# Attention masks added by VectorE together with the maximum, instead of by a product on the tensor engine

## The chip, the core and the metric

The kernel runs on one core of a Trainium2 chip. The core has a tensor engine (PE, and PEld for its weight loads), VectorE (DVE), ScalarE (ACT), GpSimd (POOL) and SyncE (SP), which run side by side and wait for each other by semaphores. Matrix products go to PSUM, here eight banks of 128 x 512 fp32; all other data is in SBUF. The metric is the device time of one execution in microseconds.

## The reference

The input is 4 images of 128 channels x 16 x 16. Four layers follow each other: a group norm with full attention over the 256 positions; a group norm with a squeeze-and-expand convolution; a token layer with sliding-window attention (8 heads of 16, window 64) and a quantized feed-forward part; and a token layer with causal attention and eight experts of which each token takes two. The change touches the two attention parts of the token layers. Cut to that:

```python
# layer 2: sliding window of 64 keys, 8 heads
scores = einsum('bhnqd,bhnkd->bhnqk', qb, k2) / sqrt(D)
scores = where(valid, scores, -1e30)      # valid: q - 64 < k <= q
attn = softmax(scores, axis=-1)
# layer 3: causal
scores = tril(einsum('biph,biqh->biqp', k, q)) - 1e10 * (1 - mask)
attn = softmax(scores / sqrt(D_HEAD), axis=-1)
```

After `reshape` the token layers of the reference see sequences of 256 tokens (one for each image).

## The kernel before, in words

Each engine has its own program, written out by hand as a list of calls (`scores(0, 1, 2)`, `largest(0, 0, 1)`, `exps(...)`); the order of these calls is the order of the work. `a` is the attention layer (0 the window or band layer, 1 the causal one), `n` the image, `u` the unit. The 256 tokens of an image are two query tiles of 128. A unit is one PSUM bank of scores: either four heads for query tile 0 with 128 keys each, or two heads for query tile 1 with 256 keys each (in the band layer only keys 64 to 255 are looked at, 192). An image has 6 units a layer (`SCORE_BANKS`, two of the first kind and four of the second), so there are 48 units in all. Images go in pairs, (0, 1) and (2, 3), and each image of a pair has four banks of its own (`lane`). The 48 units therefore fall into four stages, one for each layer and pair, 12 units each.

A unit goes through these steps:

- `scores` (tensor engine, L951 to L978): two products, with the upper and the lower part of the queries (`q_hi`, `q_lo`, L972), then a third, which adds the mask: an identity matrix in bf16 times a table of 0 and -1e30 in bf16, accumulated into the same bank (L978). In the causal layer it covers only the upper 128 keys of query tile 1. It waits for the exponentials of unit u-2, which used the same bank.
- `largest` (VectorE, L1512): one `tensor_reduce` over the whole bank gives the negated maximum of each row and head.
- `exps` (ScalarE, L627): for each head one exponential out of the bank, with the maximum as bias, and its sum by the accumulator, which a second instruction reads out.
- `turn_probs` (L996), the copy of the transposed probabilities by ScalarE (L583) or VectorE (L1570), and `mix` (L1021), the product with the values.

VectorE's list has other work between the maxima: token norms (L1463, L1468, L1474), `add_bias` and `quantize` (L1574, L1605 to L1607), `lower_queries` (L1488), `normalize` (L1591), `add_attention` (L1597). The tensor engine waits for these at `turn`, `product` and `project_out`.

The constants are packed into one array with 128 rows (`WIDTHS`) and loaded in three pieces: up to `wq`, from `wq` to `aq` (L333), and from `aq` on (L334), where the masks are.

Of the kernel before, what the change touches and what calls it, by code (L numbers as in the profile page):

```python
# [5 lines left out]
ALU = mybir.AluOpType  # L6
ACT = mybir.ActivationFunctionType
AX = mybir.AxisListType
F32 = mybir.dt.float32
BF16 = mybir.dt.bfloat16  # L10
# [6 lines left out]
T = HH * WW  # L17
TT = T // 128
NT = B * TT
HEADS, HD = 8, 16  # L20
# [10 lines left out]
RING = 4  # L31
PIECES = 4
NEG = -1e30
ROUND = 1.5 * 2.0 ** 23


WIDTHS = dict(
    group=128, vecs=8, wq=128, wk=128, wv=128, ident=128, wp=128, squeeze=96, conv=3 * 128,
    aq=256, ak=256, av=128, ao=128, ident_bf=64, band0=64, band1=128, fw=128, fb=256, mean=128,
    cq=256, ck=256, cv=128, co=128, causal0=64, causal1=128, headmask=8, halves=2, router=8,  # L40
    iota=8, b1=E * HC, b2=E,
)
AT = {}
# [11 lines left out]
def build(nc, x, packed, w1, w2, routes, out):  # L55
    with ExitStack() as ctx:
# [3 lines left out]
        def sb(name, shape, dt=F32, scope=ctx):  # L60
            return scope.enter_context(nc.sbuf_tensor(name, shape, dt))

        def each(name, shape, dt=F32, n=B, scope=ctx):
            return [sb(f"{name}{i}", shape, dt, scope) for i in range(n)]
# [4 lines left out]
        def sems(name, n=B):  # L69
            return [sem(f"{name}{i}") for i in range(n)]  # L70
# [7 lines left out]
        lane = [bank[4 * (n % 2):][:4] for n in range(B)]  # L78
# [9 lines left out]
        def const(name, lo=0, hi=None):  # L88
            return pk[:, AT[name] + lo:AT[name] + (WIDTHS[name] if hi is None else hi)]

        def vec(i):
            return pk[:, AT["vecs"] + i:AT["vecs"] + i + 1]

        ident = const("ident")
        ident_bf = const("ident_bf").bitcast(BF16)
        neghalf = sb("neghalf", [128, B])
        idle_work = sb("idle_work", [128, 512], BF16)
        bq_scaled = sb("bq_scaled", [128, 1])
# [22 lines left out]
        negmax = each("negmax", [128, 2, HEADS])  # L121
        sums = each("sums", [128, 2, HEADS])
# [41 lines left out]
        q = each("q", [128, T], scope=first_memory)  # L164
        k = each("k", [128, T], scope=first_memory)
        first_memory.close()

        kM = each("kM", [128, HEADS, T], F32R, n=2, scope=attention_memory)
# [3 lines left out]
        q_hi = each("q_hi", [128, 2, T], F32R, n=2, scope=attention_memory)  # L172
        q_lo = each("q_lo", [128, 2, T], F32R, n=2, scope=attention_memory)
# [49 lines left out]
        s_full, max_ready, exp_done, pT_full, pT_ready = (  # L223
            sems(n) for n in ("s_full", "max_ready", "exp_done", "pT_full", "pT_ready"))
# [14 lines left out]
        y_full, yc_ready, acc_ready = sem("y_full"), sem("yc_ready"), sem("acc_ready")  # L239

        A_WQ, A_WK, A_WV, A_WO = ([const(f"{layer}{n}") for layer in "ac"] for n in "qkvo")
        A_MASK = [[const(f"{kind}{i}").bitcast(BF16) for i in range(TT)] for kind in ("band", "causal")]

# [43 lines left out]
        def unit_query(u):  # L289
            return SCORE_BANKS[u][0]  # L290

        def unit_heads(n, u):

            query, heads = SCORE_BANKS[u]
            return [h ^ (2 * (n % 2)) for h in heads] if query == 1 else list(heads)
# [7 lines left out]
        def unit_keys(a, u):  # L303

            return slice(BAND_FROM if (a, unit_query(u)) == (0, 1) else 0, unit_width(u))

        def unit_width(u):

            return (unit_query(u) + 1) * 128

        def row(h):

            return HP * (h % HG) + HD * (h // HG)
# [260 lines left out]
        def _(act):  # L574
# [41 lines left out]
            def exps(a, n, u):  # L616
                act.wait_ge(max_ready[n], a * UNITS + u + 1)
                if u >= 2:

                    act.wait_ge(pT_full[n], a * UNITS + u - 1)  # L620
                if a == 0 and u < 3 and unit_query(u) == 1:

                    act.wait_ge(unseen_zeroed[n], 1)
                width, keys = unit_width(u), unit_keys(a, u)
                for i, h in enumerate(unit_heads(n, u)):
                    of = slice(i * width + keys.start, i * width + keys.stop)
                    last = nc.scalar.activation(  # L627
                        prob_of(n, u)[:, of], lane[n][u % 2][:, of], ACT.Exp,
                        bias=negmax[n][:, unit_query(u), h:h + 1], accum_out=sums[n][:, unit_query(u), row(h) // HD:row(h) // HD + 1])
                last.then_inc(exp_done[n], 1)  # L630

            def probs_turned(a, n, u):
# [247 lines left out]
        def _(pe):  # L880
            mm = nc.tensor.matmul
# [69 lines left out]
            def scores(a, n, u):  # L951
                if u == 0:
                    pe.wait_ge(q_lo_ready[n % 2], passed(a, n) + 1)
                if u == 0:
                    pe.wait_ge(kM_ready[n % 2], passed(a, n) + 1)
                if u == 1:

                    pe.wait_ge(kM_more_ready[n % 2], passed(a, n) + 1)
                if u == SECOND_HALF:
                    pe.wait_ge(kM2_ready[n % 2], HG * 16 * (passed(a, n) + 1))  # L960
                if u == 1:
                    pe.wait_ge(av_ready[n % 2], passed(a, n) + 1)
                if u >= 2:

                    pe.wait_ge(exp_done[n], a * UNITS + u - 1)
                width = unit_width(u)
                i, heads = unit_query(u), unit_heads(n, u)
                keys = unit_keys(a, u)
                dst = lane[n][u % 2][:, :].rearrange("q (h k) -> q h k", k=width)
                g = heads[0] // HG  # L970
                for part in (q_hi, q_lo):
                    mm(dst[:, :, keys], part[n % 2][:, g, i * 128:(i + 1) * 128],  # L972
                       kM[n % 2][:, heads[0]:heads[-1] + 1, keys],
                       start=(part is q_hi), stop=False, skip_group_check=True)
                seen = slice(128, T) if (a, i) == (1, 1) else keys
                dst = dst[:, :, seen]
                mask = A_MASK[a][i][:, seen].unsqueeze(1).to_broadcast(list(dst.shape))
                mm(dst, ident_bf, mask, start=False, stop=True, skip_group_check=True).then_inc(s_full[n], 1)  # L978

            def turn_probs(a, n, u):  # L980
                p = passed(a, n)
# [430 lines left out]
        def _(dve):  # L1412
            V = nc.vector
# [94 lines left out]

            def largest(a, n, u):
                dve.wait_ge(s_full[n], a * UNITS + u + 1)  # L1510
                heads = unit_heads(n, u)
                V.tensor_reduce(negmax[n][:, unit_query(u), heads[0]:heads[-1] + 1],  # L1512
                                lane[n][u % 2][:, :].rearrange("q (h k) -> q h k", h=len(heads))[:, :, unit_keys(a, u)],
                                AX.X, ALU.max, negate=True).then_inc(max_ready[n], 1)

            def best_experts(h):

# [83 lines left out]
            def quantize(n):  # L1601
# [3 lines left out]
                step(V.tensor_scalar(z[:, :, :], y[:, :, :], -1.0, 1.0, ALU.max, ALU.min))  # L1605
                step(V.tensor_scalar(z[:, :, :], z[:, :, :], 7.0, ROUND, ALU.mult, ALU.add))
                V.tensor_scalar(z[:, :, :], z[:, :, :], ROUND, 1.0 / 7.0,  # L1607
                                ALU.subtract, ALU.mult).then_inc(quantized[n % 2], 1)
# [409 lines left out]
```

## Time and profile before

| | us |
|---|---|
| median of 3 runs | 235.13 (234.49 to 237.38) |
| profiled execution | 234.18 |
| its span | 232.4 |

| engine | busy us | share of the span |
|---|---|---|
| PE | 222.7 | 96% |
| DVE | 200.0 | 86% |
| ACT | 165.2 | 71% |
| POOL | 84.3 | 36% |

The span runs from the first to the last instruction. The attention of the token layers lies between 43 and about 137 us, the experts behind it. The ends of matrix products are modelled, so a busy PE is not one at its peak. Where an instruction begins before the one ahead of it on its engine has ended, the busy time counts the overlap once.

### The profile page before, as it was taken

The numbers are of one execution on the slowest core, as the hardware profiler recorded it, in microseconds if no ns is written. First come the engines' busy times: TensorE is split into PE (matmuls) and PEld (weight loads), VectorE is DVE, ScalarE is ACT, GpSimd is POOL, SyncE is SP. The second block draws the span as 40 slices with busy tenths as digits, with TensorE's granted clock in tenths as the row PEclk, the third lists the DMA queues.
The fourth block names the chain that finished last, engine by engine and source line by source line (L and its number), as shares of the span: only waits on it lengthen the run. The fifth ranks groups of instructions, "written<-read, shape, count | busy, mean of one in ns | idle before, by whom it ended". The sixth has DMA issues, their size and how long they took to land.

```text
span 232.4 us, 4627 instructions
## 1 busy us (share of the span) xinstructions
PE 222.7 (96%) x1493; PEld 172.4 (74%) x1494; DVE 200.0 (86%) x504; ACT 165.2 (71%) x490; POOL 84.3 (36%) x149
## 2 busy tenths in 40 slices
PE   7899898899999999999999999999999999999995
PEld 2697567677776687666866678888888888888885
DVE  4679878986888988999798979999999994999886
ACT  2366355699849986999869999567658766666660
POOL 8201315158965862376515859823000000000000
PEclk9999999999999999999999999999999999999999
DMA  6920000100331201030000324212110005412001
GB/s 176 359 72 4 0 0 0 47 3 5 101 113 19 88 0 42 6 93 1 25 23 1 93 62 129 87 48 45 45 47 0 3 0 159 116 68 70 0 1 45
DMA packets 10999, 12.76 MB, mean 55 GB/s; under 512 B 1232, under 2 KB 7632, under 8 KB 10848
## 3 DMA queue, kind: packets, MB, share of 16 engines
q1 hardware_dynamic: 10544, 12.21, 17.6%
q10 hardware_dynamic: 432, 0.27, 0.4%
q8 instruction: 12, 0.20, 0.3%
q14 instruction: 11, 0.09, 0.1%
HBM read 10.87 MB, written 0.56 MB: 49 GB/s over the span
## 4 chain that ended last, share of the span: by engine, by line
PE 79%; ACT 11%; DVE 4%; DMA 3%; issue 2%; SPq 1%; POOL 0%; ACTq 0%; DVEq 0%
PE bank L996 7%; PE bank L972 7%; PE bank L1084 6%; PE bank L1072 6%; PE bank L1087 6%; PE bank L1085 6%; PE bank L1073 6%; PE bank L1074 6%; ACT early_prob L627 5%; PE bank L1021 5%; PE bank L928 3%; PE bank L939 3%; DMA pk<-packed 3%; PE bank L978 3%; ACT probT L583 2%
## 5 line engine op out<-in xcount | busy, mean ns | idle before, releaser
L657 ACT ACTIVATE hb<-bank,pk 128x512 f32<-128x512 f32 x64 | 43.0, 701 | 21.1 <-PE bank L1074 21.0
L1562 DVE TENSOR_TENSOR hlo<-hb,hhi 128x512 fp32r<-128x512 f32 x64 | 45.1, 727 | 3.2 <-ACT hhi L660 2.1
L627 ACT ACTIVATE prob<-bank,negmax 128x192 f32<-128x192 f32 (+1 forms) x64 | 29.2, 501 | 7.9 <-DVE negmax L1512 7.9
L1512 DVE TENSOR_REDUCE negmax<-bank 128x2 f32<-128x384 f32 (+2 forms) x48 | 29.7, 636 | 3.4 <-PE bank L978 3.0
L473 POOL TENSOR_TENSOR w_lo<-w_raw,w_hi 128x256 fp32r<-128x256 f32 x32 | 25.4, 794 | 2.6
L1084 PE MATMUL bank<-hhi,w_hi 128*128 128x512 f32 (+2 forms) x68 | 25.9, 381 | 0.0
L1087 PE MATMUL bank<-hlo,w_hi 128*128 128x512 f32 (+2 forms) x68 | 25.8, 379 | 0.0
L1085 PE MATMUL bank<-hhi,w_lo 128*128 128x512 f32 (+2 forms) x68 | 25.8, 379 | 0.0
L1072 PE MATMUL bank<-xhi,w_hi 128*128 128x512 f32 x64 | 25.4, 397 | 0.0
L583 ACT ACTIVATE probT<-bank 128x512 f32<-128x512 f32 x38 | 23.1, 646 | 3.3 <-PE bank L996 1.5
L1073 PE MATMUL bank<-xlo,w_hi 128*128 128x512 f32 x64 | 24.9, 390 | 0.0
L1074 PE MATMUL bank<-xhi,w_lo 128*128 128x512 f32 x64 | 24.9, 389 | 0.0
L972 PE MATMUL bank<-kM,q_hi 128*128 128x512 f32 (+1 forms) x48 | 22.6, 470 | 1.5 <-DVE kM L1498 0.9
L627 ACT ACTIVATE early_prob<-bank,negmax 128x128 f32<-128x128 f32 x64 | 23.3, 421 | 0.1
L660 ACT ACTIVATE hhi<-bank,pk 128x512 fp32r<-128x512 f32 x32 | 22.4, 700 | 0.0
L418 POOL TENSOR_TENSOR rstd<-mv,neghalf 128x2 f32<-128x2 f32 x16 | 11.5, 725 | 28.4 <-DVE mv L1468 28.4
L996 PE MATMUL bank<-pk,prob 128*128 128x128 f32 x128 | 19.1, 277 | 0.4 <-ACT prob L627 0.4
L972 PE MATMUL bank<-kM,q_lo 128*128 128x512 f32 (+1 forms) x48 | 18.1, 376 | 0.0
L471 POOL CAST w_hi<-w_raw 128x256 fp32r<-128x256 f32 x32 | 14.5, 453 | 8.8 <-DVE ht L1474 4.6
L996 PEld LDWEIGHTS bank<-pk,prob 128*128 128x128 f32 x128 | 14.7, 141 | 3.3 <-issue 1.6
L627 ACT ACTIVATION_READ_ACCUMULATOR prob<-bank,negmax 128x1 f32 x64 | 16.7, 261 | 0.0
L627 ACT ACTIVATION_READ_ACCUMULATOR early_prob<-bank,negmax 128x1 f32 x64 | 16.7, 262 | 0.0
(161 smaller groups left out, 510.6 us busy)
## 6 DMA issues: line engine op xcount, KB each, us to landing
w_raw<-w SPq DMA_DIRECT2D x16, 256.0 KB, 3.2
comb_b<-routes SPq DMA_DIRECT2D x16, 256.0 KB, 3.3
pk<-packed SPq DMA_DIRECT2D x1, 1281.0 KB, 8.6
kM<-k_parts SPq DMA_DIRECT2D x32, 32.0 KB, 1.9
pk<-packed SPq DMA_DIRECT2D x1, 560.0 KB, 5.9
xs<-x SPq DMA_DIRECT2D x3, 128.0 KB, 2.7
out<-acc SPq DMA_DIRECT2D x3, 128.0 KB, 1.7
xs<-x ACTq DMA_DIRECT2D x1, 128.0 KB, 2.9
```

What stands on the lines that cost most here:

```text
L627: last = nc.scalar.activation(prob_of(n, u)[:, of], lane[n][u % 2][:, of], ACT.Exp, bias=negmax[n][:, unit_query(u), h:h + 1], accum_out=s ...
L657: nc.scalar.activation(hb[blk % 2][:, j, :], h_bank[j][:, :], ACT.Relu, bias=bias).then_inc(h_ready, 1)
L972: mm(dst[:, :, keys], part[n % 2][:, g, i * 128:(i + 1) * 128], kM[n % 2][:, heads[0]:heads[-1] + 1, keys], start=(part is q_hi), stop=Fal ...
L996: last = nc.tensor.transpose(lane[n][2][:, i * 128:(i + 1) * 128], prob_of(n, u)[:, i * 128:(i + 1) * 128], ident)
L1072: mm(h_bank[j][:, :], w_hi[e][:, 0, chunk], xhi[:, cols], start=True, stop=False)
L1073: mm(h_bank[j][:, :], w_hi[e][:, 0, chunk], xlo[:, cols], start=False, stop=False)
L1074: mm(h_bank[j][:, :], w_lo[e][:, 0, chunk], xhi[:, cols], start=False, stop=True).then_inc(h_full, 1)
L1084: mm(sums, w_hi[e][:, 1, chunk], hhi[blk % 2][:, j, cols], start=(j == 0), stop=False)
L1085: mm(sums, w_lo[e][:, 1, chunk], hhi[blk % 2][:, j, cols], start=False, stop=False)
L1087: last = mm(sums, w_hi[e][:, 1, chunk], hlo[blk % 2][:, j, cols], start=False, stop=(j == HC - 1))
L1512: V.tensor_reduce(negmax[n][:, unit_query(u), heads[0]:heads[-1] + 1], lane[n][u % 2][:, :].rearrange("q (h k) -> q h k", h=len(heads))[:, ...
L1562: V.tensor_tensor(hlo[blk % 2][:, j, :], hb[blk % 2][:, j, :], hhi[blk % 2][:, j, :].bitcast(F32), ALU.subtract).then_inc(hlo_ready, 1)
```

## The change

The product with the identity is gone, and the second product of a unit (`q_lo`) closes it. VectorE, in place of one reduction for a unit, issues one `tensor_tensor_reduce` for each head: it reads the scores in PSUM and the mask in SBUF, writes -(score + mask) over the scores in the same bank, and gives the smallest of these values, which is the negated maximum. The exponential takes the values with a scale of -1. The masks are now fp32 tables of the full width (`band0` 128, `band1` 256, `causal1` 256 columns, of which query tile 0 uses the second half), and the bf16 identity is gone: 640 columns in place of 448.

```diff
-        A_MASK = [[const(f"{kind}{i}").bitcast(BF16) for i in range(TT)] for kind in ("band", "causal")]
+        A_MASK = [[const("band0"), const("band1")], [const("causal1", 128, 256), const("causal1")]]
...
-                        bias=negmax[n][:, unit_query(u), h:h + 1], accum_out=...)
+                        bias=negmax[n][:, unit_query(u), h:h + 1], scale=-1.0, accum_out=...)
...
                 for part in (q_hi, q_lo):
-                    mm(dst[:, :, keys], part[n % 2][:, g, i * 128:(i + 1) * 128],
-                       kM[n % 2][:, heads[0]:heads[-1] + 1, keys],
-                       start=(part is q_hi), stop=False, skip_group_check=True)
-                seen = slice(128, T) if (a, i) == (1, 1) else keys
-                dst = dst[:, :, seen]
-                mask = A_MASK[a][i][:, seen].unsqueeze(1).to_broadcast(list(dst.shape))
-                mm(dst, ident_bf, mask, start=False, stop=True, skip_group_check=True).then_inc(s_full[n], 1)
+                    last = mm(dst[:, :, keys], part[n % 2][:, g, i * 128:(i + 1) * 128],
+                              kM[n % 2][:, heads[0]:heads[-1] + 1, keys],
+                              start=(part is q_hi), stop=(part is q_lo), skip_group_check=True)
+                last.then_inc(s_full[n], 1)
...
             def largest(a, n, u):
                 dve.wait_ge(s_full[n], a * UNITS + u + 1)
-                heads = unit_heads(n, u)
-                V.tensor_reduce(negmax[n][:, unit_query(u), heads[0]:heads[-1] + 1],
-                                lane[n][u % 2][:, :].rearrange("q (h k) -> q h k", h=len(heads))[:, :, unit_keys(a, u)],
-                                AX.X, ALU.max, negate=True).then_inc(max_ready[n], 1)
+                i, width, keys = unit_query(u), unit_width(u), unit_keys(a, u)
+                for at, h in enumerate(unit_heads(n, u)):
+                    of = slice(at * width + keys.start, at * width + keys.stop)
+                    scored = lane[n][u % 2][:, of]
+                    last = V.tensor_tensor_reduce(
+                        out=scored, in0=scored, in1=A_MASK[a][i][:, keys], scale=-1.0, scalar=LARGEST,
+                        op0=ALU.add, op1=ALU.min, accum_out=negmax[n][:, i, h:h + 1])
+                last.then_inc(max_ready[n], 1)
```

VectorE's instructions of the kernel before in the third stage (causal layer, images 0 and 1), between the two `add_bias` calls; bank5 and bank4 are units 3 and 4 of image 1:

```order
L1574 TENSOR_TENSOR fy1<-bank6,pk 128x256
L1512 TENSOR_REDUCE negmax1<-bank5 128x4
L1605 TENSOR_SCALAR fz1<-fy1 128x256
L1606 TENSOR_SCALAR fz1<-fz1 128x256
L1607 TENSOR_SCALAR fz1<-fz1 128x256
L1512 TENSOR_REDUCE negmax1<-bank4 128x2
```

The same place with the change, where `pk` is the packed constants with the mask:

```order
L1575 TENSOR_TENSOR fy1<-bank6,pk 128x256
L1512 ISA bank5,negmax1<-bank5,pk 128x128
L1512 ISA negmax1 128x1
L1512 ISA bank5,negmax1<-bank5,pk 128x128
L1512 ISA negmax1 128x1
L1512 ISA bank5,negmax1<-bank5,pk 128x128
L1512 ISA negmax1 128x1
L1512 ISA bank5,negmax1<-bank5,pk 128x128
L1512 ISA negmax1 128x1
L1606 TENSOR_SCALAR fz1<-fy1 128x256
```

One reduction over four heads has become four fused instructions, each with a second instruction that writes one column of `negmax`; the order of all else is kept.

The tensor engine's instructions of the kernel before at the same place:

```order
L972 MATMUL bank1<-kM0,q_hi0 128x512
L972 MATMUL bank1<-kM0,q_lo0 128x512
L978 MATMUL bank1<-pk 128x512
L996 MATMUL bank6<-pk,early_prob1 128x128 x4
L972 MATMUL bank4<-kM1,q_hi1 128x512
L972 MATMUL bank4<-kM1,q_lo1 128x512
L978 MATMUL bank4<-pk 128x2x128
L914 MATMUL bank2<-w_eff,hT2 128x128 x2
```

And with the change:

```order
L972 MATMUL bank1<-kM0,q_hi0 128x512
L972 MATMUL bank1<-kM0,q_lo0 128x512
L993 MATMUL bank6<-pk,early_prob1 128x128 x4
L972 MATMUL bank4<-kM1,q_hi1 128x512
L972 MATMUL bank4<-kM1,q_lo1 128x512
L914 MATMUL bank2<-w_eff,hT2 128x128 x2
```

Each unit has lost its third product, and nothing has changed places.

## Rows read from the trace of the kernel before

**Rows 1.** The page, section 1: busy us (share of the span) and instructions.
```profile
PE 222.7 (96%) x1493; PEld 172.4 (74%) x1494; DVE 200.0 (86%) x504; ACT 165.2 (71%) x490; POOL 84.3 (36%) x149
```

**Rows 2.** Stages: length, busy PE, PEld, DVE, ACT, POOL, then clock and DMA.
```profile
43.00:57.00 14.00, 14.00 (x125) 10.00 (x125) 10.86 (x22) 13.25 (x63) 7.63 (x14) 1.00 0.05 13
64.80:81.80 17.00, 15.95 (x137) 11.22 (x135) 15.31 (x46) 14.66 (x66) 11.12 (x18) 1.00 0.25 73
90.20:105.50 15.30, 15.29 (x123) 10.57 (x119) 14.84 (x41) 13.06 (x57) 7.32 (x11) 1.00 0.17 46
116.60:133.00 16.40, 16.19 (x126) 10.92 (x124) 14.64 (x47) 14.86 (x67) 8.36 (x14) 1.00 0.13 39
sum 62.70, PE 61.42 PEld 42.71 DVE 55.65 ACT 55.83 POOL 34.44; mean PE 15.36 PEld 10.68 DVE 13.91 ACT 13.96 POOL 8.61
```

**Rows 3.** Waits, 43 to 135 us: who waited for whom, us, times, longest.
```profile
ACT prob L627 <- DVE negmax L1512: 7.9, 4, 2.3
...
DVE negmax L1512 <- PE bank L978: 3.0, 9, 0.7
DVE q_lo L1488 <- ACT q_hi L583: 2.7, 4, 1.6
```

**Rows 4.** The chain that ended last: shares, then one piece (start us, us).
```profile
PE 79%; ACT 11%; DVE 4%; DMA 3%; issue 2%; SPq 1%; POOL 0%; ACTq 0%; DVEq 0%
PE bank L996 7%; PE bank L972 7%; PE bank L1084 6%; PE bank L1072 6%; PE bank L1087 6%; PE bank L1085 6%; PE bank L1073 6%; PE bank L1074 6%; ACT early_prob L627 5%; PE bank L1021 5%; PE bank L928 3%; PE bank L939 3%; DMA pk<-packed 3%; PE bank L978 3%; ACT probT L583 2%
...
97.13 1.50 ACT early_prob L627 x8
```

**Rows 5.** Groups by shape, L1512: busy us, mean ns; idle before, releaser.
```profile
L1512 DVE TENSOR_REDUCE negmax<-bank 128x4 f32<-128x512 f32 x16 | 10.9, 678 | 0.6 <-PE bank L978 0.5
L1512 DVE TENSOR_REDUCE negmax<-bank 128x2 f32<-128x512 f32 x16 | 10.5, 680 | 1.2 <-PE bank L978 1.1
...
L1512 DVE TENSOR_REDUCE negmax<-bank 128x2 f32<-128x384 f32 x16 | 8.7, 550 | 1.5 <-PE bank L978 1.5
```

**Rows 6.** Timeline of VectorE: start us, length us of all in the row.
```profile
90.49 0.75 DVE L1591 TENSOR_TENSOR attnT<-bank,rT 128x256 f32<-128x256 f32 x2
91.15 1.28 DVE L1512 TENSOR_REDUCE negmax<-bank 128x2 f32<-128x512 f32 x2
...
93.26 0.49 DVE L1463 BATCH_NORM_STATS2 stats<-t 128x6 f32<-128x128 f32 x2
...
129.28 0.15 DVE L1526 FIND_INDEX8 topi<-top,lg 128x8 uint32<-128x8 f32 x1
129.36 0.07 DVE L1526 MATCH_VALUE_LOAD topi<-top,lg 128x8 f32 x1
```

**Rows 7.** Timeline of ScalarE, an exponential and its accumulator read.
```profile
97.13 0.36 ACT L627 ACTIVATE early_prob<-bank,negmax 128x128 f32<-128x128 f32 x1
97.38 0.20 ACT L627 ACTIVATION_READ_ACCUMULATOR early_prob<-bank,negmax 128x1 f32 x1
97.47 0.37 ACT L627 ACTIVATE early_prob<-bank,negmax 128x128 f32<-128x128 f32 x1
```

**Rows 8.** Timeline of the tensor engine around two mask products.
```profile
97.12 0.28 PE L978 MATMUL bank<-pk 128*128 128x256 bf16 x1
97.16 0.48 PE L972 MATMUL bank<-kM,q_hi 128*128 128x512 f32 x1
...
99.32 0.39 PE L978 MATMUL bank<-pk 128*128 128x512 bf16 x1
99.54 0.27 PE L996 MATMUL bank<-pk,early_prob 128*128 128x128 f32 x1
```

**Rows 9.** DMA issues: size, median us from issue to landing.
```profile
pk<-packed SPq DMA_DIRECT2D x1, 1281.0 KB, 8.6
```

**Rows 10.** Timelines of SyncE and VectorE near the program's start.
```profile
2.58 0.43 SPq L334 DMA_DIRECT2D pk<-packed  x1
...
12.47 0.28 DVE L1658 TENSOR_REDUCE w_sum<-pk 128x1 f32<-128x128 f32 x1
```

More of the change, by code:

```diff
@@ L33 @@
 NEG = -1e30
+LARGEST = 3e38
 ROUND = 1.5 * 2.0 ** 23
@@ L38 @@
     group=128, vecs=8, wq=128, wk=128, wv=128, ident=128, wp=128, squeeze=96, conv=3 * 128,
-    aq=256, ak=256, av=128, ao=128, ident_bf=64, band0=64, band1=128, fw=128, fb=256, mean=128,
-    cq=256, ck=256, cv=128, co=128, causal0=64, causal1=128, headmask=8, halves=2, router=8,
+    aq=256, ak=256, av=128, ao=128, band0=128, band1=256, fw=128, fb=256, mean=128,
+    cq=256, ck=256, cv=128, co=128, causal1=256, headmask=8, halves=2, router=8,
     iota=8, b1=E * HC, b2=E,
@@ L94, in build @@
         ident = const("ident")
-        ident_bf = const("ident_bf").bitcast(BF16)
         neghalf = sb("neghalf", [128, B])
@@ L628, in exps @@
                         prob_of(n, u)[:, of], lane[n][u % 2][:, of], ACT.Exp,
-                        bias=negmax[n][:, unit_query(u), h:h + 1], accum_out=sums[n][:, unit_query(u), row(h) // HD:row(h) // HD + 1])
+                        bias=negmax[n][:, unit_query(u), h:h + 1], scale=-1.0, accum_out=sums[n][:, unit_query(u), row(h) // HD:row(h) // HD + 1])
                 last.then_inc(exp_done[n], 1)
@@ L1972 @@
     ki = np.arange(256)[None, :]
-    def bf16_pairs(v):
-        bits = v.astype(f32).view(np.uint32)
-        return ((bits + 0x7FFF + ((bits >> 16) & 1)) >> 16).astype(np.uint16).view(f32)
     def mask(valid):
-        return bf16_pairs(np.where(valid, 0.0, NEG))
+        return np.where(valid, 0.0, NEG).astype(f32)
     band = [(ki <= qi + 128 * i) & (ki > qi + 128 * i - 64) for i in range(2)]
-    causal = [ki <= qi + 128 * i for i in range(2)]
+    causal = ki <= qi + 128
     ch = np.arange(128)
@@ L1992 @@
         ao=paired_rows(a["L2_attn_Wo"].T),
-        ident_bf=bf16_pairs(np.eye(128)), band0=mask(band[0][:, 0:128]), band1=mask(band[1]),
+        band0=mask(band[0][:, 0:128]), band1=mask(band[1]),
         fw=a["L2_ffn_weight"], fb=np.tile(a["L2_ffn_bias"][None, :], (128, 2)),
@@ L1997 @@
         cv=a["L3_attn_W_V"].reshape(128, 128).T, co=paired_rows(a["L3_attn_W_O"].T),
-        causal0=mask(causal[0][:, 0:128]), causal1=mask(causal[1]),
+        causal1=mask(causal),
         headmask=(ch[:, None] // HP == np.arange(HEADS)[None, :] % HG).astype(f32),
```

## The prediction

> **What bounds the kernel now.** I read the busy times first, then the four stages in which attention scores are made, then the waits of all engines between 43 and 135 us, then the chain of waits, then the pitch of single instructions.
>
> The busy times say little alone: the tensor engine shows 96% of the span, but its ends are modelled, and VectorE shows 86% [rows 1]. VectorE's share of the four stages that hold all 48 score units is what matters: 10.86 of 14.0 us, 15.31 of 17.0, 14.84 of 15.3 and 14.64 of 16.4, in all 55.65 of 62.7 us, so it has 7.05 us free there, and in the third stage it is 97% busy [rows 2]. ScalarE is as full (55.83 us) [rows 2], and where it idles it waits for VectorE's maxima: 7.9 us in four places. VectorE itself waits for the mask product's end 3.0 us in nine places and for `q_hi` from ScalarE 2.7 us [rows 3]. The chain of waits stands 79% on the tensor engine [rows 4], which is the argument for the change; but its two products for scores (L972) and transposes of probabilities (L996) have 7% each, 32.5 us, the mask products (L978) themselves 3%, 7 us, and in the third stage it passes over to ScalarE's exponentials, as at 97.13 us [rows 4]. So three engines go round together: products, maximum, exponentials, and the product of unit u waits for the exponentials of unit u-2. A gain on one is worth what the other two leave of it. The one with most work added decides.
>
> **What goes from the tensor engine.** 48 mask products: 16 with 512 columns, 16 with 384, 16 with 256. Between the start of a 512-column one and the next instruction lie 0.22 us, for a 256-column one 0.04 us [rows 8], and for 384 columns I take the middle, 0.13: 16 x (0.22 + 0.13 + 0.04) = 6.2 us. At the 512-column rate for all it is 16 x (0.22 + 0.165 + 0.11) = 7.9 us. I take 7. Nothing of it is worth anything while VectorE is later than the products.
>
> **What VectorE gets.** Now 48 reductions, 32 over 512 values and 16 over 384, of 0.68 and 0.55 us each [rows 5]. But the next instruction starts before the former's end: two reductions over 512 take 1.28 us together, so their pitch is 0.60 and each has a tail of 0.08 under the next. With that tail taken off, two operations on 256 values in 0.75 us have a pitch of 0.34 (two inputs, one of them in PSUM, as in the new operation), and two on 128 values in 0.49 one of 0.21 [rows 6]. That is a line of about 0.075 us plus 1.04 ns a value; 192 values give 0.27 and 384 give 0.47. What goes: 32 x 0.60 + 16 x 0.47 = 26.7 us.
>
> What comes is one fused operation for each head, 4 images x 2 attention layers x 16 = 128: per image and layer 8 heads with query tile 0 (128 values) and 8 with query tile 1 (192 in the band layer, 256 in the causal one), so 64 x 0.21 + 32 x 0.27 + 32 x 0.34 = 33.0 us. The order of instructions shows what the diff does not: behind each stands a second instruction that writes out the accumulator. That is 128 more. No row of VectorE shows one. From below it costs nothing, if it fits into the tail of the main one. The nearest short pair on VectorE has a pitch of 0.08 us and a full time of 0.15 (129.28 to 129.36) [rows 6]. ScalarE does the same thing today: its accumulator reads start 0.25 us after the exponential and the next exponential 0.09 us behind that [rows 7]. I take 0.09, for it is the same kind of instruction and agrees with VectorE's 0.08; ends 0 and 0.15. Sum: 33.0 + 128 x 0.09 = 44.5 us, less 26.7 = **17.8 us more work for VectorE**, 4.5 in each stage against 0.46 to 3.14 us that it has free. The fused operation also writes its result back into PSUM. No VectorE instruction does that now; bounds are nothing and the 0.15 us of a whole short instruction per head, and I take nothing, because operations that read PSUM follow the same line as those that don't.
>
> One place where the Trainium skill speaks against me, or rather for a worse result: the page VectorE: DVE Perf Modes, section on the DRAIN, says that the next operation does not begin until the pipe of the former is empty. Its section on two Vector instructions with no wait between them says the other thing, that one which is not held starts earlier, and that an operation with an accumulator output is two instructions. By the DRAIN rule the sum is the serial rival below; by the rows (0.60 against 0.68) the trace sides with the second section.
>
> **How the added work becomes time.** Stage by stage the work must still be done in one order. VectorE would have 55.65 + 17.8 = 73.5 us in the four stages. The fullest stage shows 97% [rows 2]; at that, they last 75.7 us, 13.0 more than 62.7. If the waits inside stay in proportion (89% now) they last 82.8, 20.1 more; if every gap closes, 73.5, 10.8 more. I take the 97%, since the tensor engine is lighter by 7 us and waits for VectorE, and not the other way. Behind the late maxima stand, on VectorE, the token norms (`norm`), `quantize` and the copies of transposed probabilities, and for these the tensor engine's next `turn` and `product` wait; so a late stage start is not made good between stages, where nothing changes.
>
> The remaining edits together: the exponential's scale is a constant in the same instruction and gets no price. The constants in the second load grow by 192 columns, 96 KB on 1281 KB. It takes 8.6 us to land [rows 9], so 0.6 more in proportion. Issued at 2.58 it lands at 11.2, and its first reader, VectorE's weight sum, starts at 12.47 behind other work [rows 10], so 0.6 later is still in time; uncovered it costs 0.6 us.
>
> The sum against the profiled execution: 234.2 + 13.0 = 247.2 us. The median of the runs (235.13) stands 0.95 over that execution, so 248.
>
> **Rivals.**
> 1. Serial instructions: each main one runs to its end (pitch plus the 0.08 us of tail) and each read takes 0.15 us. 64 x 0.29 + 32 x 0.35 + 32 x 0.42 + 128 x 0.15 = 62.4, less 26.7 = 35.7 more; (55.65 + 35.7) / 0.97 = 94.2, 31.5 more: 267. Against it: overlap in every pair of rows 6. For it: the new form is in no row. Half-way (reads 0.15, mains overlapped): 256. Chance 0.15.
> 2. Absorbed: the reads cost under 0.03 us and the stages fill to 97%: 6.3 + 128 x 0.02 = 8.9 more, (55.65 + 8.9) / 0.97 = 66.5, 3.8 more; and the tensor engine gives 1 or 2 back between: about 237. For it: VectorE idles 3.1 us in the first stage. Against: 0.46 in the third. Chance 0.14.
> 3. The other side: the tensor engine is the bound after all, as its 79% of the chain says [rows 4]. The mask products stand in that chain with 7 us, which is my price for them as well. There each unit's products end 0.04 to 0.22 us sooner. Full price 7 us: 227 profiled, 228 as a median. It decides where VectorE's added work fits in its free time: under 7.05 us in all, which needs reads at below 0.01 us each, since the fused operations alone add 6.3. Chance 0.09.
> 4. The clock. It is 1.00 in every stage, the upper of its two levels (2.4 GHz) [rows 2], and stayed so where the tensor engine was idle 1.05 of 17 us. If longer waits for VectorE drop it for one stage, some 8 us of chain on products and transposes there (a quarter of the 32.5) take twice as long: 256. Nothing in the trace shows a fall. Chance 0.04.
> 5. That the mask products do not go: the listed order has none, and the chance is 0.01.
>
> **Numbers.** The forecast (reads between 0.05 and 0.13, some gap left) has 0.57 and its own range is 242 to 256: 243 with reads at 0.05 and full stages (6.3 + 6.4 = 12.7; 68.4 / 0.97 = 70.5, 7.8 more), 255 with the waits in proportion. The range over all cases is **238 to 262**: it leaves out rival 3, the low end of rival 2 (0.04) and the high end of rival 1 (0.07). A measurement of this kernel can tell about 2% from no change, 230.4 to 239.8. Faster 0.09 (rival 3), within 2% 0.15 (rivals 2 and 5), slower 0.76.
>
> **What would show it.** In the profile after: no mask products, and the tensor engine's idle time up, put down to ScalarE's exponentials or to VectorE; 128 fused rows of about 0.28, 0.35 and 0.42 us on line 1512 and 128 rows of accumulator reads; the pitch between a fused operation and the next 0.30, 0.36 and 0.43; VectorE at 95% or more in all four stages; ScalarE's wait for maxima well over 7.9 us. The start of the last stage's first maximum late by three quarters of the whole loss; the expert layer behind it as long as before. I am wrong if a fused operation and its read have a pitch of under 0.24 us at 128 values, or if VectorE shows gaps of over 2 us in the third stage while the kernel is no slower: then the loop was not bound by it.

## The result: slower by 2%, less than half of what was forecast

| | before | after | ratio, 95% interval |
|---|---|---|---|
| median us, first comparison (4 runs each) | 234.9 | 240.03 (238.96 to 240.89) | 1.0199, 1.015 to 1.0249 |
| the changed kernel once more (6 runs) | 234.86 | 240.75 (239.78 to 241.66) | 1.023, 1.0191 to 1.0268 |
| profiled execution, us | 234.18 | 240.89 | |
| its span, us | 232.4 | 239.1 | |

The forecast was 248 (238 to 262). The direction is right and the range holds the time, but the loss is 5.1 us where 13 were forecast.

The page of the changed kernel, busy times first, then the granted clock in 40 slices, then the chain that ended last:

```profile
PE 221.0 (92%) x1445; PEld 172.7 (72%) x1446; DVE 209.2 (87%) x712; ACT 166.1 (69%) x490; POOL 84.3 (35%) x149
...
PEclk9999999999999979999999999999999999999998
...
PE 62%; DVE 27%; ACT 6%; issue 2%; DMA 1%; POOL 0%; SPq 0%; ACTq 0%; DVEq 0%
DVE bank L1512 10%; PE bank L1081 6%; PE bank L1084 6%; PE bank L1069 6%; PE bank L1082 6%; PE bank L1070 6%; PE bank L1071 6%; PE bank L993 4%; PE bank L928 3%; DVE negmax L1512 3%; PE bank L1018 3%; PE bank L939 2%; DVE ht L1471 2%; DVE stats L1460 2%; ACT early_prob L627 2%
```

Against [rows 1] the tensor engine lost its 48 mask products and VectorE grew from 504 to 712 instructions, but by 9.2 us of busy time only. The chain moved as forecast: VectorE has 27% of it where it had 4% [rows 4], and the fused operation (L1512) heads it. One digit of the clock in the middle of the row fell to 7; more on that below.

The new operation by shape (busy us, mean ns of one; idle before), with the reads of the accumulator:

```profile
L1512 DVE DVE_READ_ACCUMULATOR2_ANT negmax<- 128x1 f32 x128 | 17.7, 139 | 0.0
L1512 DVE CUSTOM_DVE_ANT_0 bank<-bank,pk 128x128 f32<-128x128 f32 x64 | 16.5, 320 | 0.1
L1512 DVE CUSTOM_DVE_ANT_0 bank<-bank,pk 128x256 f32<-128x256 f32 x32 | 12.6, 454 | 0.2 <-PE bank L972 0.2
L1512 DVE CUSTOM_DVE_ANT_0 bank<-bank,pk 128x192 f32<-128x192 f32 x32 | 10.6, 384 | 0.1
```

The times of one (0.320, 0.384, 0.454 us) are 0.03 to 0.04 over the forecast ones, and the old idle time before the maxima [rows 5] has all but gone. What counts, however, is the pitch, the time from the start of one to the start of the next. The timeline of VectorE at a four-head unit, and at a two-head one (start us, length us):

```profile
98.47 0.29 DVE L1512 CUSTOM_DVE_ANT_0 bank<-bank,pk 128x128 f32<-128x128 f32 x1
98.67 0.14 DVE L1512 DVE_READ_ACCUMULATOR2_ANT negmax<- 128x1 f32 x1
98.67 0.33 DVE L1512 CUSTOM_DVE_ANT_0 bank<-bank,pk 128x128 f32<-128x128 f32 x1
98.92 0.14 DVE L1512 DVE_READ_ACCUMULATOR2_ANT negmax<- 128x1 f32 x1
98.92 0.33 DVE L1512 CUSTOM_DVE_ANT_0 bank<-bank,pk 128x128 f32<-128x128 f32 x1
...
47.39 0.35 DVE L1512 CUSTOM_DVE_ANT_0 bank<-bank,pk 128x192 f32<-128x192 f32 x1
47.66 0.13 DVE L1512 DVE_READ_ACCUMULATOR2_ANT negmax<- 128x1 f32 x1
47.66 0.39 DVE L1512 CUSTOM_DVE_ANT_0 bank<-bank,pk 128x192 f32<-128x192 f32 x1
47.98 0.13 DVE L1512 DVE_READ_ACCUMULATOR2_ANT negmax<- 128x1 f32 x1
```

The read of one head and the fused operation of the next start at the same time. Behind a read the pitch is 0.25 us at 128 values and 0.32 at 192; at 256 values it is 0.38. The forecast was 0.30, 0.36 and 0.43. The first fused operation of each piece has no read in front of it; it is shorter (0.29 and 0.35 us) and has a pitch of 0.20 and 0.27. The whole timeline of the four stages goes like that: 100 fused operations start together with a read, at these longer pitches, and 28 don't, at 0.20 to 0.21, 0.27 to 0.28 and 0.34 us. Another kind of operation pays nothing for the read: a copy of 512 values has a pitch of 0.60 us with a read in front and without.

The four stages, each from its first maximum to its last (length, busy PE, PEld, DVE, ACT, POOL, clock, DMA), with the change:

```profile
43.58:58.62 15.04, 13.19 (x116) 9.79 (x116) 13.19 (x75) 13.85 (x65) 7.93 (x15) 1.00 0.05 13
66.31:83.07 16.76, 14.30 (x122) 10.01 (x120) 16.45 (x92) 13.67 (x60) 10.61 (x16) 1.00 0.26 72
95.07:112.57 17.50, 14.97 (x128) 10.69 (x126) 17.19 (x93) 15.17 (x64) 8.60 (x13) 1.00 0.12 35
122.93:140.41 17.48, 15.50 (x127) 10.84 (x126) 16.97 (x98) 15.71 (x68) 8.43 (x14) 1.00 0.12 35
sum 66.78, PE 57.96 PEld 41.33 DVE 63.79 ACT 58.40 POOL 35.56; mean PE 14.49 PEld 10.33 DVE 15.95 ACT 14.60 POOL 8.89
```

and the kernel before, cut at its own first and last maxima (these are other cuts than in [rows 2]):

```profile
sum 61.01, PE 59.87 PEld 41.83 DVE 54.27 ACT 56.40 POOL 34.27; mean PE 14.97 PEld 10.46 DVE 13.57 ACT 14.10 POOL 8.57
```

VectorE is busy 88, 98, 98 and 97% of the stages. Its busy time grew by 63.79 - 54.27 = 9.5 us, its idle time fell from 6.74 to 2.99, and 9.5 - 3.75 is the 5.8 us by which the stages are longer. The waits between 43 and 142 us (who for whom, us, times, longest) say who is late now; ScalarE waits for maxima 10.8 us, 7.9 before [rows 3]:

```profile
ACT prob L627 <- DVE negmax L1512: 9.4, 5, 2.3
...
ACT early_prob L627 <- DVE negmax L1512: 1.4, 4, 0.6
```

And this is a piece of the chain of waits in the third stage, which before ran there over ScalarE's exponentials [rows 4]:

```profile
98.55 0.20 DVE bank L1512
98.76 0.06 DVE negmax L1512
98.81 0.19 DVE bank L1512
```

### The profile page after: what moved, and what is told of

Read it like the earlier page. It is cut to its first block, busy times and chain, and to the rows that moved or that the text cites. A ratio compares the mean times of both kernels' runs of the same rounds, so it can differ in the third digit from the quotient of the medians.

```text
span 239.1 us, 4739 instructions
## 1 busy us (share of the span) xinstructions
PE 221.0 (92%) x1445; PEld 172.7 (72%) x1446; DVE 209.2 (87%) x712; ACT 166.1 (69%) x490; POOL 84.3 (35%) x149
## 4 chain that ended last, share of the span: by engine, by line
PE 62%; DVE 27%; ACT 6%; issue 2%; DMA 1%; POOL 0%; SPq 0%; ACTq 0%; DVEq 0%
DVE bank L1512 10%; PE bank L1081 6%; PE bank L1084 6%; PE bank L1069 6%; PE bank L1082 6%; PE bank L1070 6%; PE bank L1071 6%; PE bank L993 4%; PE bank L928 3%; DVE negmax L1512 3%; PE bank L1018 3%; PE bank L939 2%; DVE ht L1471 2%; DVE stats L1460 2%; ACT early_prob L627 2%
## 5 line engine op out<-in xcount | busy, mean ns | idle before, releaser
L1512 DVE CUSTOM_DVE_ANT_0 bank<-bank,pk 128x128 f32<-128x128 f32 (+2 forms) x128 | 39.3, 370 | 0.4 <-PE bank L972 0.2
L627 ACT ACTIVATE prob<-bank,negmax 128x192 f32<-128x192 f32 (+1 forms) x64 | 28.7, 476 | 9.5 <-DVE negmax L1512 9.4
L972 PE MATMUL bank<-kM,q_hi 128*128 128x512 f32 (+1 forms) x48 | 21.4, 447 | 4.4 <-ACT early_prob L627 2.7
L627 ACT ACTIVATE early_prob<-bank,negmax 128x128 f32<-128x128 f32 x64 | 23.0, 399 | 1.4 <-DVE negmax L1512 1.4
L993 PE MATMUL bank<-pk,prob 128*128 128x128 f32 x128 | 20.1, 287 | 2.4 <-ACT prob L627 1.9
L418 POOL TENSOR_TENSOR rstd<-mv,neghalf 128x2 f32<-128x2 f32 x16 | 11.5, 725 | 30.6 <-DVE mv L1465 30.6
L1512 DVE DVE_READ_ACCUMULATOR2_ANT negmax<- 128x1 f32 x128 | 17.7, 139 | 0.0
L1018 PE MATMUL bank<-probT,vh 128*32 128x128 f32 x384 | 15.5, 284 | 0.9 <-DVE probT L1571 0.7
```

The lines of the kernel that those rows point to most:

```text
L627: last = nc.scalar.activation(prob_of(n, u)[:, of], lane[n][u % 2][:, of], ACT.Exp, bias=negmax[n][:, unit_query(u), h:h + 1], scale=-1.0, ...
L972: last = mm(dst[:, :, keys], part[n % 2][:, g, i * 128:(i + 1) * 128], kM[n % 2][:, heads[0]:heads[-1] + 1, keys], start=(part is q_hi), s ...
L993: last = nc.tensor.transpose(lane[n][2][:, i * 128:(i + 1) * 128], prob_of(n, u)[:, i * 128:(i + 1) * 128], ident)
L1512: last = V.tensor_tensor_reduce(out=scored, in0=scored, in1=A_MASK[a][i][:, keys], scale=-1.0, scalar=LARGEST, op0=ALU.add, op1=ALU.min, a ...
```

## The experiments

To compare profiles I cut each at the first maximum of each of the four stages. Below, "stage lengths" are the distances between these, the last one being that to the end of the span, and "from the first maximum" is their sum. What lies before the first maximum varies between profiles, by 2 to 3 us (last section), and the medians contain it.

| kernel | stage lengths, us | from first maximum | median us (before beside it) |
|---|---|---|---|
| before | 22.41 25.72 26.11 115.14 | 189.38 | |
| after | 22.73 28.76 27.86 116.17 | 195.52 | 240.03 (234.9) |
| after, again | 22.71 30.29 27.87 116.14 | 197.01 | 240.75 (234.86) |
| bf16 masks (the twin) | 22.73 27.28 27.87 116.17 | 194.05 | 241.52 (234.9) |
| the twin, again | 22.72 27.29 27.87 116.12 | 194.00 | 240.33 (234.86) |
| both masks | 23.20 27.69 27.98 116.17 | 195.04 | 241.41 (234.9) |
| no mask product | 22.01 25.49 25.71 114.95 | 188.16 | 233.4 (234.9) |
| plain add, then maximum | 28.03 33.85 34.41 122.97 | 219.26 | 266.92 (234.9) |
| two-head units fused | 22.17 26.57 26.45 115.29 | 190.48 | 236.25 (235.06) |
| four-head units fused | 22.68 26.59 26.94 115.38 | 191.59 | 237.08 (235.06) |
| before, quantizing on GpSimd | 22.41 26.10 26.49 115.11 | 190.11 | 235.75 (235.06) |
| twin, quantizing on GpSimd | 22.70 26.78 27.78 116.17 | 193.43 | 238.72 (235.06) |
| before, lighter quantizing | 22.41 25.68 26.11 115.16 | 189.36 | 235.0 (234.86) |
| twin, lighter quantizing | 22.71 26.03 26.68 116.09 | 191.51 | 237.06 (234.86) |

**The fused operation alone, on the old constants.** The masks stay the bf16 tables of the kernel before, and the second load keeps its size (one line of the table of widths, against the changed kernel). I call this kernel the twin:

```diff
-    aq=256, ak=256, av=128, ao=128, band0=128, band1=256, fw=128, fb=256, mean=128,
+    aq=256, ak=256, av=128, ao=128, ident_bf=64, band0=64, band1=128, fw=128, fb=256, mean=128,
...
```

> The change with its masks left in the packed bf16 tables of the kernel before, so that the constants have the old 448 columns. Theory A: the loss is VectorE's added work (fused pitches 0.25, 0.315 and 0.38 us measured, 11.6 us in all) less the time it had free (7.05 us), 4.5 us, and 0.6 us more for the wider constants at the start. Then this runs at 239.4, and its first maximum stands at 43.0 us and not at 43.6. Theory C: the later start has nothing to do with the constants; then it stays at 240.0.

241.52 us, ratio 1.0244 (1.016 to 1.0328), and on a second comparison 240.33, ratio 1.0214 (1.0162 to 1.0266). Neither 239.4 nor 240.0 came: three of the first four executions, the profiled one with its late start among them, are over 2 us longer than the fourth (239.14). The constants cost nothing that shows in the stages: fused operations last as long on bf16 masks, and the first maximum starts at 43.58 and 42.89 in the two profiles of the changed kernel (43.02 before), at 46.05 and 45.50 in the two of the twin, so the wider load is not what delays it. What this twin gives is a profile of the change without its fall of the clock: from the first maximum 4.67 us are lost, 0.32, 1.56, 1.76 and 1.03 by stage.

> f_all_bf16 once more. Theory C (late start by itself, not by the constants) and equal fused pitches: the same as after_again within 0.5 us. If bf16 masks or the narrower constants help, 0.6 us or more faster.

The start varied again and the stages did not: their lengths repeat to 0.05 us.

**The relief of the tensor engine, taken by itself and taken back.** Here the kernel before without its mask products, and then the twin with the product left in (the mask is added twice, which no exponential can tell):

```diff
 # no mask product, on the kernel before
-                mm(dst, ident_bf, mask, start=False, stop=True, ...).then_inc(s_full[n], 1)
+                last.then_inc(s_full[n], 1)
 # both masks, on the twin: these lines are not there
-                if fused(a, n, u):
-                    last.then_inc(s_full[n], 1)
-                    return
```

> The kernel before without the mask products and with nothing in their place: the masks are left out, so this is not the reference's attention. It gives the worth of the tensor engine's part alone. Theory A: the stages are held by VectorE (89% busy), so 1 to 3 us faster than before, 232 to 234. Theory B: the chain's 7 us come back whole, 228.

> As f_all_bf16, but the mask products stay on the tensor engine too: the mask is added twice, which leaves the result as it is. Theory A: the lighter tensor engine gave nothing back while it waited for VectorE, so this is within 1 us of f_all_bf16, 239 to 241. Theory B: the tensor engine's 7 us were given back and hid most of a larger loss, then this is 4 to 7 us slower than f_all_bf16, 244 to 247.

Without the products: 233.4 us, ratio 0.9919 (0.9887 to 0.9952), 1.5 us; from the first maximum 1.2. The products had 6 to 8 us by my price, so most of it was under other work already. With them left in beside the fused operation the median is equal (241.41 against 241.52), by accident, since three of the twin's four executions are the long ones of its late start (last section); from the first maximum the profile gives 1.0 us, 0.47 and 0.41 of it in the first two stages. The stages of that kernel:

```profile
sum 67.35, PE 62.61 PEld 43.38 DVE 64.25 ACT 58.41 POOL 35.05; mean PE 15.65 PEld 10.85 DVE 16.06 ACT 14.60 POOL 8.76
```

4.6 us more on the tensor engine than in the changed kernel cost 0.6 us of stage. Theory B wanted 4 to 7; the relief did not hide a large loss.

**A plain addition, then one maximum a unit.** It measures an in-place addition in PSUM without the accumulator (against the changed kernel):

```diff
+                    last = V.tensor_tensor(scored, scored, A_MASK[a][i][:, keys], ALU.add)
+                step(last)
                 V.tensor_reduce(negmax..., AX.X, ALU.max, negate=True)
```

> The change with a plain addition for each head, in place in PSUM, and then one reduction for the whole unit, as before the change: no accumulator reads, but 48 more long reductions. It prices the read: if the pitch of a plain addition on 128 values is 0.21 us, as the line from the rows of before says, the read costs 0.04 of the fused pitch of 0.25; if it is 0.25, the read is free and the write into PSUM costs the 0.04. VectorE's added work is 33.0 us at 0.21, 0.27 and 0.34 and some 0.1 us for each of 48 waits, 38 in all. Theory A: 38 less 7 free, 31 us more than before: 266. If the stages only fill to 97%, (55.65 + 38) / 0.97 = 96.5, 34 more: 269. Theory B would give 7 less, 259.

266.92 us, ratio 1.1379 (1.1296 to 1.1461). Four additions in a row, two of 192 and two of 256 values, on its timeline, and one reduction:

```profile
43.97 0.62 DVE L1513 TENSOR_TENSOR bank<-bank,pk 128x192 f32<-128x192 f32 x2
...
45.10 0.88 DVE L1513 TENSOR_TENSOR bank<-bank,pk 128x128 f32<-128x128 f32 x4
46.01 0.69 DVE L1515 TENSOR_REDUCE negmax<-bank 128x4 f32<-128x512 f32 x1
...
106.12 0.76 DVE L1513 TENSOR_TENSOR bank<-bank,pk 128x256 f32<-128x256 f32 x2
```

```profile
L1513 DVE TENSOR_TENSOR bank<-bank,pk 128x128 f32<-128x128 f32 x64 | 14.1, 288 | 0.1
```

One of 128 lasts 0.288, so four in 0.88 have a pitch of (0.88 - 0.288) / 3 = 0.197; in the same way 0.62 - 0.355 = 0.265 at 192 and 0.76 - 0.422 = 0.34 at 256 (0.355 and 0.422 are the means of their groups). I had taken 0.21, 0.27 and 0.34: the main operations were priced right, and writing back into PSUM costs nothing that shows. A fused operation that starts together with a read has 0.25, 0.315 and 0.38, and one without a read in front the 0.20, 0.27 and 0.34 of the plain addition. So **the read costs 0.04 to 0.05 us**, not 0.09, and only where a fused operation stands behind it.

The time met the 266 of the expectation in part by luck. The granted clock fell in this kernel too, in several places (the lowest digit of its page is 6); its mean was 0.946 to 0.966 in the four executions, and the sum had no term for that.

**Half of the change.** Fused only where `unit_query(u)` is 1 (two heads of 192 or 256 values a unit), and only where it is 0 (four heads of 128):

```diff
+        def fused(a, n, u):
+            return unit_query(u) == 1      # the other kernel: == 0
```

> f_all_bf16 only in the 32 units of two heads (query tile 1); the 16 units of four heads keep the mask product and the one reduction. VectorE's added work: 32 x 0.16 us (two fused at 0.315 or 0.38 for one reduction at 0.47 or 0.60) = 5.1, so 1.3 in each stage, against 3.1, 1.7, 0.5 and 1.8 free. Theory A (added less free, stage by stage): only the third stage grows, by 0.8, and the lighter tensor engine is worth at most what it was alone, 1.5: 234 to 236. Theory D, that any added work on VectorE comes back in proportion (5.1 of 11.6 parts of the whole loss of 5 to 6): 237.4.

> f_all_bf16 only in the 16 units of four heads. Added: 16 x 0.40 = 6.4 us, 1.6 in each stage. Theory A: the third grows by 1.1, the others by nothing or little: 235 to 236.5. Theory D: 238.

236.25 us, ratio 1.0047 (1.0015 to 1.0078), and 237.08, ratio 1.0078 (1.0043 to 1.0114), both between the two theories. From the first maximum the halves lose 1.1 and 2.2, together 3.3, the whole 4.67. The loss is not in proportion to the work: a smaller piece fits in idle time to a larger part, as "added work less free time" says. But the four-head half lost twice the 1.1 that this rule gave it, 0.87 of it in the second stage, which should have stayed. The rule has the sign of the curve and not its size.

**VectorE made lighter elsewhere.** First, the quantizing of the tokens for images 1 and 3 is moved to GpSimd, on the kernel before and on the twin; the last steps of the weight split wait behind it:

```diff
+                if n % 2:
+                    pool.wait_ge(ffn_copied[l], done + 1)
+                    G.tensor_scalar(z[:, :, :], y[:, :, :], -1.0, 1.0, ALU.max, ALU.min).then_inc(q_step, 1)
...
-            quantize(1)
```

> The kernel before with the quantization of images 1 and 3 (three operations of 0.29 us, one of which is held up to 0.7) moved from VectorE to GpSimd, whose weight splits step behind it: VectorE loses 1.3 us of work in the second and in the third stage. Theory A: VectorE holds the third stage, less the second: 0.5 to 2 us faster than before, 233 to 234.5. If it does not hold them, no change, or slower, as GpSimd needs 0.7 us for each of these.

> The same move in f_all_bf16. With the fused operations VectorE is full in the second and third stage, so theory A expects both stages shorter by about the 1.3 us each: 2 to 2.6 us faster than f_all_bf16, 238 to 239. If VectorE is not the bound of the change, no difference.

235.75 us, ratio 1.0032 (0.9992 to 1.0071), where a gain was expected, and 238.72, ratio 1.014 (1.009 to 1.019). The two stay inconclusive: from the first maximum the first is 0.7 us longer than the kernel before, the second only 0.6 us shorter than the twin (193.43 against 194.05, where 2 to 2.6 were expected), and two of the three GpSimd operations took 1.08 us where VectorE needs 0.28, as this row of the second kernel shows (in the bracket, its wait):

```profile
102.36 1.08 POOL L435 TENSOR_SCALAR fz<-fy 128x256 f32<-128x256 f32 x1 [2.70 <-DVE fy L1599]
```

Something else was needed that takes work from VectorE and gives it to nobody. So, two of the three quantizing operations are left out, which leaves token values that are not the reference's:

```diff
-                step(V.tensor_scalar(z[:, :, :], y[:, :, :], -1.0, 1.0, ALU.max, ALU.min))
-                step(V.tensor_scalar(z[:, :, :], z[:, :, :], 7.0, ROUND, ALU.mult, ALU.add))
-                V.tensor_scalar(z[:, :, :], z[:, :, :], ROUND, 1.0 / 7.0,
+                V.tensor_scalar(z[:, :, :], y[:, :, :], 0.0, 1.0 / 7.0,
```

> The kernel before with two of the three operations of each quantization left out (the token values are then not the reference's): VectorE is relieved of 4 operations in the second and 4 in the third stage, between 0.3 and 0.8 us each (collisions with GpSimd included), 1.7 us a stage, and nothing is put on another engine. Read from the stages in the trace, from the first maximum on. Theory A: the third stage, 96% full, shortens by 0.5 to 1.7 us, the second, 92% full, by less; 1 to 2.5 us in all.

> The same left out of f_all_bf16, where VectorE is 98% full in these stages. Theory A: each shortens by 1.2 us or more, 2.5 to 3.5 us in all, more than r_before does. If some other engine is the bound of the change (ScalarE, 82 to 90% in these stages), both shorten by under 0.5 us.

On the kernel before: 235.0 us, ratio 1.0025 (0.9989 to 1.0062). On the twin: 237.06, ratio 1.0083 (1.0042 to 1.0123), 3.3 under the twin in the same comparison and 2.5 under it from the first maximum (191.51). The second and third stage, first maximum to first maximum, of the lightened kernel before:

```profile
66.35:92.03 25.68, 24.64 (x230) 18.53 (x228) 21.31 (x57) 22.07 (x86) 15.27 (x25) 1.00 0.19 52
92.03:118.14 26.11, 25.86 (x237) 19.00 (x236) 21.89 (x59) 22.95 (x86) 13.90 (x22) 1.00 0.12 33
```

of the twin, and of the lightened twin:

```profile
68.22:95.51 27.29, 23.67 (x218) 17.97 (x217) 25.52 (x113) 22.33 (x86) 15.91 (x25) 1.00 0.19 52
95.51:123.38 27.87, 24.65 (x225) 18.73 (x224) 25.93 (x114) 23.33 (x86) 13.94 (x22) 1.00 0.11 30
```

```profile
66.30:92.33 26.03, 23.46 (x218) 17.98 (x217) 23.82 (x109) 22.19 (x86) 15.83 (x25) 1.00 0.19 53
92.33:119.01 26.68, 24.81 (x225) 18.68 (x224) 24.78 (x111) 23.07 (x86) 13.92 (x22) 1.00 0.12 32
```

1.7 us of VectorE's work taken out of each stage of the kernel before (third number pair: 22.98 and 23.59 there) changed the lengths by 0.04 and 0.00 us. 1.7 and 1.2 taken out of the twin's shortened them by 1.26 and 1.19. **Before the change this work of VectorE's does not hold the stages, in spite of the 97% in the third; with it, it does.** For these two stages that is shown, not only argued. For the kernel before it is a miss of the expectation, which gave it 1 to 2.5 us. What held its stages no run shows: without the mask products it gained 1.2 us, not more.

**The changed kernel again**, for the clock:

> The change once more, beside f_all_again, on one chip. From the first maximum to the end it took 195.5 us in its profile and f_all_bf16 194.0; all of this lies between the second and the third stage, where the granted clock was under 1. If that fall of the clock is a thing of single runs, the two kernels agree here within 0.5 us, 240.

240.75 us, within 0.5 of the twin's 240.33 as expected. But the clock fell in the same place, for longer. Windows of 2 us in that profile:

```profile
81.00:83.00 2.00, 0.97 (x20) 0.54 (x18) 1.97 (x15) 1.23 (x7) 1.26 (x2) 1.00 0.00 0
83.00:85.00 2.00, 1.46 (x6) 1.14 (x6) 1.39 (x6) 1.78 (x8) 1.13 (x3) 0.53 0.01 4
85.00:87.00 2.00, 2.00 (x22) 1.57 (x22) 0.84 (x3) 1.19 (x5) 1.80 (x3) 0.50 0.00 0
87.00:89.00 2.00, 2.00 (x7) 1.71 (x6) 1.14 (x3) 0.38 (x1) 0.00 (x0) 0.50 0.00 0
89.00:91.00 2.00, 2.00 (x11) 1.65 (x10) 0.75 (x1) 1.03 (x2) 0.13 (x1) 0.77 0.00 0
```

and the same place in the second profile of the twin, 2.6 us later:

```profile
83.00:85.00 2.00, 1.20 (x20) 0.80 (x20) 1.97 (x15) 0.88 (x4) 1.82 (x3) 1.00 0.00 0
85.00:87.00 2.00, 0.83 (x10) 0.66 (x10) 1.63 (x9) 2.00 (x10) 0.70 (x1) 1.00 0.00 0
87.00:89.00 2.00, 2.00 (x27) 1.73 (x27) 1.97 (x6) 1.85 (x9) 1.66 (x4) 1.00 0.02 4
```

In the changed kernel, behind the last maximum of the second stage, the granted clock goes from 1.00 to 0.50 (2.4 to 1.2 GHz) for almost 7 us, after two microseconds in which the tensor engine was busy for 0.97. In the first profile it did so for some 3.4 us, after 2 us with 1.23 busy and within the next 2 us, with 0.75. The tensor engine's longest wait there, 1.6 us, is for ScalarE's exponentials (L627), which wait 1.1 us for VectorE's maxima. The second stage is 1.5 and 3.0 us longer for it than in the twin (28.76 and 30.29 against 27.28). But the twin has the same two waits, was busy 1.20 and 0.83 of 2 us there, and 1.55 and 0.44 in its first profile, and kept its clock both times.

The mean clock of whole executions shows the same difference: it is 0.993 or lower in seven of the ten executions of the changed kernel, in one of ten of the twin and in one of 61 of the kernel before. Why one and not the other stays open; the masks and their load are all that differs between the two. That their medians are close says little here, since the twin, for its part, has more long executions of the kind of the last section: its four with neither took 238.95 to 239.43 us, the changed kernel's three without a fall 238.96 to 239.93.

## Why the prediction was wrong, step by step

**The mechanism: right.** The kernel is slower because VectorE becomes the bound of the score stages. The chain, the waits for maxima and the pitches of the main operations agree with it, and the two lightened kernels show it for the second and third stage. That VectorE all but held the third stage before, which the 97% was taken to mean, was not so. The last stage's first maximum is late by 5.67 of 6.7 us in the profile of the change and by 3.64 of 4.67 us in the stages of the twin (78%), where three quarters were forecast, and what lies behind it is 1.0 us longer, which is the last stage's own share.

**The step that failed: the price of the accumulator read, "I take 0.09".** It measured 0.045, and that only 100 times of 128, where another fused operation stands behind the read. The row of ScalarE [rows 7] was the wrong neighbour, and so was the short pair with a pitch of 0.08 [rows 6]: on VectorE the next operation starts together with the read. The reads cost 100 x 0.045 = 4.5 us, where 11.5 of the 17.8 were theirs. By pitch the added work was 12 x 0.205 + 52 x 0.25 + 9 x 0.275 + 23 x 0.315 + 7 x 0.34 + 25 x 0.38 = 37.1, less 26.7 = 10.4 us. By busy time it was 9.5. The 0.9 us between the two probably are tails: a reduction with nothing behind it counted its 0.08 us as busy, up to 48 x 0.08 = 3.8 in all; I did not separate them.

Put into the prediction's own sum, 4.5 for the reads gives VectorE 33.0 + 4.5 - 26.7 = 10.8 us more, the stages (55.65 + 10.8) / 0.97 - 62.7 = 5.8 more, and 241 us as a median. This one term is nearly the whole miss.

**What follows from it, against the 13.0 of the sum.** The stages lost 5.8 us: work 9.5 instead of 17.8 (8.3 less), and idle time closed 3.8 instead of 4.8 (1.0 more), so 7.2 less. Then 1.1 us came back between the stages (5.8 in them, 4.67 from first maximum to first maximum and end in the twin), against my sentence that a late start is not made good there. On top of 4.67 stand 1.5 for the clock, which the forecast had at nothing, and 0.56 for a later first maximum: 6.7, the difference of the profiled executions; the medians differ by 5.1.

**The 97%.** With the measured 10.4 us it gives (55.65 + 10.4) / 0.97 = 68.1, 5.4 more: close to the 5.8 that the stages lost, in part by luck. The first stage stayed at 88%, so a share read from the fullest stage does not hold for all four; the other three went to 97 and 98%.

**The tensor engine's relief:** 1.2 to 1.5 us of my 7 on the kernel before, and 1.0 beside the fused operations, where I had said nothing. Rival 3 wanted all 7 and falls. Its 79% of the chain was no price.

**Serial instructions (rival 1):** refuted. An operation that lasts 0.32 us has its successor after 0.25. The Trainium skill, page VectorE: DVE Perf Modes, section on two Vector instructions with no wait between them, has it right: an accumulator output is two instructions, and what is not held starts earlier. Its section on the DRAIN, taken for every operation, would have given 267; it says itself that an operation that is not held starts earlier, and the trace agrees with that.

**Absorbed (rival 2):** nearest in time, at 237, and half right in its reason: the reads cost 0.035 on average over all 128, where it wanted under 0.03 and took 0.02, and 1.1 us came back between the stages, as its 1 or 2 us said.

**The clock (rival 4):** part of it came, at 1.5 and 3.0 us in the profiled executions instead of 8. That the waits for VectorE bring it is not shown, since the twin has the same waits and kept its clock; the kernel of plain additions, in which the tensor engine waits far longer, had the lowest clock of all. "Nothing in the trace shows a fall" holds for the kernel before alone.

**The constants:** priced at nothing, rightly as far as the load goes. Whether they have to do with the falls of the clock is open.

## What to carry to other kernels

Before adding work to an engine, measure the pitch of exactly that instruction, with the second instruction that it brings, at the head of a row of them and inside it; a neighbour's price on another engine was off by a factor of two, and with 128 of them that was the largest error. A busy share of 97% is not yet a bound: take some work off and see whether the stage moves. And of a product removed from the engine that heads the chain, expect what the next engine leaves of it: here a fifth.

## What the runs showed of the hardware beyond that

**The start varies.** In the two profiles of the twin and in that of the two-head kernel the first maximum stands at 45.50 to 46.22 us, in all others at 42.84 to 43.96. Ten of 61 executions of the kernel before, and five of ten of the twin, are about 2.5 us longer than the rest; that this is the same late start is likely, and no trace of such an execution of the kernel before is there to show it. The first products, of the kernel before and of a late start of the twin:

```profile
5.35 1.24 PE L1094 MATMUL bank<-idle_work 128*128 128x512 bf16 x5
...
9.49 0.59 PE L1098 MATMUL bank<-hn,pk 128*128 128x256 f32 x2
```

```profile
5.50 2.29 PE L1101 MATMUL bank<-idle_work 128*128 128x512 bf16 x5
...
11.12 1.06 PE L1105 MATMUL bank<-hn,pk 128*128 128x256 f32 x2
```

The same products take 1.8 times as long, although both profiles list the granted clock there as 1.00. Whoever compares profiles cuts this off, as I did at the first maximum.

**GpSimd holds VectorE up.** Three like operations on VectorE before, and what GpSimd did meanwhile:

```profile
99.53 0.28 DVE L1605 TENSOR_SCALAR fz<-fy 128x256 f32<-128x256 f32 x1
99.84 0.70 DVE L1606 TENSOR_SCALAR fz<-fz 128x256 f32<-128x256 f32 x1
100.58 0.29 DVE L1607 TENSOR_SCALAR fz<-fz 128x256 f32<-128x256 f32 x1
```

```profile
99.65 0.75 POOL L473 TENSOR_TENSOR w_lo<-w_raw,w_hi 128x256 fp32r<-128x256 f32 x1
```

The middle one takes 0.70 us instead of 0.29 and ends 0.14 us behind GpSimd's instruction. Of the twelve such operations of this kernel six took over 0.3 us, and each of the six ends 0.14 or 0.15 us behind an instruction of GpSimd's. The Trainium skill, page SBUF — State Buffer, section on the two separate sides, says that the two share a port pair that is an exclusive lock for a whole instruction, on VectorE's side for operations in a 2-port mode or with two SBUF inputs; the trace agrees in kind, and shows VectorE held, not GpSimd.
